# Moving a scale product, an x transposition, one weight group, two bias adds and small products in a decoder kernel

### Which function is being tuned?

```python
def attention(x, wq, wk, wv, wo, bq, bk, bv, bo):      # x is 4 x 256 x 256, 16 heads of 128
    w = codes * jnp.repeat(scales, 32, axis=0)         # each of the four weights, FP4 codes in f32
    q, k, v = x @ wq + bq, x @ wk + bk, x @ wv + bv
    attn = softmax(q @ k.T / sqrt(128))                # per batch and head
    return (attn @ v) @ wo + bo

x = layernorm(x + attention(x, ...))
x = layernorm(x + int8_smoothquant_expert(x, fside, ctx))   # per batch: gate/up, silu, down
logits = clip(x @ gate_w.T, -50, 50); rw = softmax(top_2(logits))
deltas = softmax(expert_atom_weights) @ atoms          # 8 x 2048
weighted = deltas * sigmoid(importance)
contrib = segment_sum((x[:, cols] * (rw @ weighted[top_2])).T, rows)   # mask_idx -> (rows, cols)
x = layernorm(x + x @ W.T + contrib.T)
```

### What does the change do?

Of the three products that spread scales (`spread_first`), the third moves from ahead of the loop to step -2, after the first q and k projections; the transposition of the second x (`turn_x(1)`, with `high_x` and `low_x`) moves from step -1 to the same place, and the third group's `make`, `high` and `lower` follow. The sixth group (c = 5) is prepared in step -1 with the fourth and fifth, where it was in step 0. GpSimd adds the output bias to x (`add_bias`) at the end of steps 0 and 1, behind the low parts of the weights; before, it did that in steps -1 and 0 ahead of them. The 16 small products of the atoms and the 16 of equal indices are issued two to a slot over eight slots, where they were four to a slot over four, and what follows them (the scatter of the table, the loads of it and the split of it) comes four to six slots later.

```diff
--- before.py
+++ after.py
@@ -62,7 +62,7 @@
 
 def prep_step(c):
 
-    return FIRST - 1 if c < 3 else max(c - 5, -1) if c < 8 else c - 6 if c < 32 else c if c < 44 else c + 4
+    return FIRST - 1 if c < 3 else max(c - 6, -1) if c < 6 else c - 5 if c < 8 else c - 6 if c < 32 else c if c < 44 else c + 4
 
 
 def low_step(c):
@@ -118,12 +118,12 @@
 STATS3_AT = [CHAIN_AT[3] + t for t in (24, 48, 78, 108)]
 RSTD3, NORM3, STORE = 1, 4, 5
 
-IDX_TURN, MIX_TURN, ATOMS_MM, SAME_MM = 15, 20, 24, 34
+IDX_TURN, MIX_TURN, ATOMS_MM, SAME_MM = 15, 20, 24, 36
 ZERO_AT, FFN_IN = 12, 24
 WT_AT = [100, 108]
-SCATTER_AT = 51
-RAW_AT = 144
-WALL_AT = 157
+SCATTER_AT = 57
+RAW_AT = 150
+WALL_AT = 161
 
 
 def program(nc, a, out):
@@ -602,18 +602,15 @@
                         power(2, [(t - RSTD3) // 2])
 
             lower(0)
-            lower(2)
             for n in range(FIRST, STEPS + 1):
+                if n == FIRST + 1:
+                    lower(2)
                 for c in range(8, NG):
                     if low_step(c) == n and lowered_by(c) == "pool":
                         lower(c)
                 tail(PER * n)
                 if 0 <= n + 1 < STEPS:
                     normalise(n + 1)
-                if n == -1:
-                    add_bias(0)
-                if n == 0:
-                    add_bias(1)
                 tail(PER * n + 1)
                 tail(PER * n + 2)
                 tail(PER * n + 3)
@@ -621,6 +618,8 @@
                 for c in groups_at(n):
                     if c < 8 and lowered_by(c) == "pool":
                         lower(c)
+                if n in (0, 1):
+                    add_bias(n)
                 if n == 1:
                     pool.dma_start(idx_row[:, :], a["L0_ffn_mask_idx"].rearrange("(a n) -> a n", a=1)
                                    .broadcast_to([P, NS])).then_inc(rows_in, 16)
@@ -913,19 +912,19 @@
                     pe.wait_ge(mix_made, 1)
                     pe.wait_ge(gates_exp, 1)
                     pe.transpose(link_ps[0:ATOMS, 0:EXPERTS], mix, ident[0:EXPERTS, 0:EXPERTS]).then_inc(mix_turned, 1)
-                for quarter in range(4):
-                    if s == ATOMS_MM + quarter:
-                        if quarter == 0:
+                for part8 in range(8):
+                    if s == ATOMS_MM + part8:
+                        if part8 == 0:
                             pe.wait_ge(atoms_in, 16)
                             pe.wait_ge(mix_read, 1)
-                        for t in range(4 * quarter, 4 * quarter + 4):
+                        for t in range(2 * part8, 2 * part8 + 2):
                             last = pe.matmul(link_ps[:, t * EXPERTS:(t + 1) * EXPERTS], atoms_sb[:, t * P:(t + 1) * P],
                                              mix_t, start=True, stop=True)
                         last.then_inc(deltas_made, 1)
-                    if s == SAME_MM + quarter:
-                        if quarter == 0:
+                    if s == SAME_MM + part8:
+                        if part8 == 0:
                             pe.wait_ge(scaled_made, 1)
-                        for t in range(4 * quarter, 4 * quarter + 4):
+                        for t in range(2 * part8, 2 * part8 + 2):
                             last = pe.matmul(link_ps[:, t * EXPERTS:(t + 1) * EXPERTS], same[:, t, :],
                                              scaled[:, t * EXPERTS:(t + 1) * EXPERTS], start=True, stop=True)
                         last.then_inc(sums_made, 1)
@@ -979,13 +978,14 @@
             turn_x(0, flat(score))
             pe.wait_ge(blocks_made, 3)
             pe.wait_ge(blocks_in, 16 * STAGES)
-            for c in range(STAGES):
+            for c in range(2):
                 pe.matmul(first_banks[c], blocks, block_rows[:, c, :], start=True, stop=True).then_inc(spread_first, 1)
             pe.wait_ge(b_in, 48)
             pe.transpose(o_bank[:, 0:3 * HEADS], brow, ident[0:3 * HEADS, 0:3 * HEADS]).then_inc(bias_turned, 1)
             pe.wait_ge(consts, CONSTS)
             for n in range(FIRST, STEPS + 1):
-                if n == -1:
+                if n == FIRST + 1:
+                    pe.matmul(first_banks[2], blocks, block_rows[:, 2, :], start=True, stop=True).then_inc(spread_first, 1)
                     turn_x(1, flat(ptp))
                 if 0 <= n < STEPS:
                     turn_probs(n)
@@ -1221,10 +1221,10 @@
             act.activation(bias[:, 0:HEADS], o_bank[:, 0:HEADS], ACT.Copy, scale=SCALE)
             act.copy(bias[:, HEADS:], o_bank[:, HEADS:3 * HEADS]).then_inc(bias_ready, 1)
             act.wait_ge(bias_ready, 1)
-            high(2)
             for n in range(FIRST, STEPS + 1):
-                if n == -1:
+                if n == FIRST + 1:
                     high_x(1, flat(ptp))
+                    high(2)
                 if 0 <= n < STEPS:
                     high_probs(n)
                 tail(PER * n)
@@ -1476,11 +1476,11 @@
                         then(dve.tensor_tensor(same[:, tiles, :],
                                                idx_row[:, :].rearrange("p (t s) -> p t s", t=NS_TILES)[:, tiles, :],
                                                idx_f[:, tiles].unsqueeze(2).broadcast_to([P, 8, P]), ALU.is_equal))
-                if s == ATOMS_MM + 6:
-                    dve.wait_ge(deltas_made, 4)
+                if s == ATOMS_MM + 10:
+                    dve.wait_ge(deltas_made, 8)
                     dve.tensor_tensor(scaled[:, :], link_ps[:, 0:P], gates[:, :], ALU.mult).then_inc(scaled_made, 1)
-                if s == SAME_MM + 5:
-                    dve.wait_ge(sums_made, 4)
+                if s == SAME_MM + 9:
+                    dve.wait_ge(sums_made, 8)
                     dve.tensor_copy(summed[:, :], link_ps[:, 0:P]).then_inc(summed_made, 1)
                 for half, at in ((0, SAME_MM + 6), (1, SAME_MM + 10)):
                     if s == at:
@@ -1575,10 +1575,10 @@
             make(0)
             make(1)
             lower(1)
-            make(2)
             dve.wait_ge(bias_ready, 1)
             for n in range(FIRST, STEPS + 1):
-                if n == -1:
+                if n == FIRST + 1:
+                    make(2)
                     low_x(1, flat(ptp))
                 if 0 <= n < STEPS:
                     low_probs(n)
```

### What did one profiled run look like?

One profiled execution on the slowest core, in us unless ns is written; L12 is line 12 of the kernel. 1 busy time (PEld: TensorE's weight loads), 2 busy tenths in 40 slices (PEclk: granted clock), 3 DMA queues, 4 the chain that ended last, 5 costly groups with the idle time before them and its releaser, 6 DMA issues.

```text
span 477.0 us, 9065 instructions
## 1 busy us (share of the span) xinstructions
PE 424.3 (89%) x3127; PEld 395.6 (83%) x3127; DVE 343.6 (72%) x792; ACT 293.0 (61%) x760; POOL 251.1 (53%) x326
## 2 busy tenths in 40 slices
PE   5789999899999999999998988999888979894585
PEld 2679899899999999999998978898888868673473
DVE  2367829989888867689788848879777866875434
ACT  2366526576677779978787545877675755443121
POOL 4195324688987966785464531535473325513214
PEclk9999979999999999999999989999999999999668
DMA  4446997355486682005463410154320000000000
GB/s 131 132 107 192 184 152 220 57 122 113 101 100 139 119 272 38 1 7 125 106 124 100 92 19 0 43 100 115 88 88 2 1 1 1 2 22 23 1 23 22
DMA packets 41170, 39.21 MB, mean 82 GB/s; under 512 B 7164, under 2 KB 39644, under 8 KB 40668
## 3 DMA queue, kind: packets, MB, share of 16 engines
q1 hardware_dynamic: 38120, 36.62, 33.5%
q0 software_dynamic: 2624, 1.72, 2.2%
q10 hardware_dynamic: 380, 0.30, 0.3%
HBM read 35.39 MB, written 3.22 MB: 81 GB/s over the span
## 4 chain that ended last, share of the span: by engine, by line
PE 49%; DVE 17%; POOL 10%; ACT 8%; DMA 7%; issue 6%; SPq 2%; ACTq 0%; POOLq 0%; DVEq 0%
PE qk_ps L635 4%; PE ptp L694 4%; POOL prob L493 4%; PE qk_ps L637 4%; PE qk_ps L636 4%; DMA scal<-in_L_attn_wo_scales 3%; DMA table<-summed,place 3%; POOL w_lo L480 3%; PE o_ps L635 2%; PE o_ps L637 2%; PE o_ps L636 2%; PE out_ps L635 2%; DVE qk_lo L1294 2%; PE score L635 2%; PE score L636 2%
## 5 line engine op out<-in xcount | busy, mean ns | idle before, releaser
L493 POOL TENSOR_SCALAR prob<-prob,rinv 128x256 f32<-128x256 f32 x128 | 82.8, 693 | 117.0 <-DVE rinv L1288 116.8
L480 POOL TENSOR_TENSOR w_lo<-code,w_hi 128x512 fp32r<-128x512 f32 x55 | 80.7, 1468 | 33.2 <-ACT w_hi L1032 32.9
L635 PE MATMUL qk_ps<-xt_hi,w_hi 128*128 128x256 f32 x256 | 79.9, 312 | 6.0 <-DVE qk_lo L1294 2.1
L1294 DVE SCALAR_TENSOR_TENSOR qk_lo<-qk_ps,bias,qk_hi 128x256 fp32r<-128x256 f32 x128 | 55.8, 477 | 27.0 <-ACT qk_hi L1063 26.8
L637 PE MATMUL qk_ps<-xt_hi,w_lo 128*128 128x256 f32 x256 | 73.9, 288 | 0.0
L636 PE MATMUL qk_ps<-xt_lo,w_hi 128*128 128x256 f32 x256 | 73.7, 288 | 0.0
L1071 ACT ACTIVATE o_hi<-o_ps,bias 128x256 fp32r<-128x256 f32 x64 | 30.4, 476 | 58.0 <-PE o_ps L637 58.0
L1053 ACT ACTIVATE prob<-score,negmax 128x256 f32<-128x256 f32 x128 | 59.8, 477 | 6.9 <-DVE negmax L1306 6.6
L1063 ACT ACTIVATE qk_hi<-qk_ps,bias 128x256 fp32r<-128x256 f32 x128 | 54.0, 478 | 15.6 <-PE qk_ps L637 15.6
L635 PEld LDWEIGHTS qk_ps<-xt_hi,w_hi 128*128 128x128 f32 x256 | 50.2, 196 | 7.7 <-DVE qk_lo L1294 3.4
L1306 DVE TENSOR_REDUCE negmax<-score 128x2 f32<-128x512 f32 x64 | 43.6, 682 | 11.2 <-PE score L637 10.9
(11 more groups left out here) (298 smaller groups left out, 1289.3 us busy)
## 6 DMA issues: line engine op xcount, KB each, us to landing
code<-in_L_attn_wq_codes SPq DMA_DIRECT2D x14, 256.0 KB, 2.6
code<-in_L_attn_wv_codes SPq DMA_DIRECT2D x14, 256.0 KB, 2.6
code<-in_L_attn_wo_codes SPq DMA_DIRECT2D x14, 256.0 KB, 2.8
scal<-in_L_attn_wo_scales SPq DMA_DIRECT2D x56, 64.0 KB, 2.6
scal<-in_L_attn_wq_scales SPq DMA_DIRECT2D x52, 64.0 KB, 3.6
code<-in_L_attn_wk_codes SPq DMA_DIRECT2D x13, 256.0 KB, 2.8
scal<-in_L_attn_wk_scales SPq DMA_DIRECT2D x52, 64.0 KB, 4.3
scal<-in_L_attn_wv_scales SPq DMA_DIRECT2D x52, 64.0 KB, 3.5
```

The lines of the kernel that those rows point to most:

```text
L480: pool.tensor_tensor(weights(c, w_lo_sb), code[c % STAGES][:, :], weights(c, w_hi_sb).bitcast(F32), ALU.subtract).then_inc(w_lo["pool"], 1)
L493: pool.tensor_scalar(prob[n % 2][:, q, :], prob[n % 2][:, q, :], rinv[n % 2][:, q:q + 1], 1.0, ALU.mult, ALU.mult).then_inc(prob_made, 1)
L635: pe.matmul(dst, lh, rh, start=start, stop=False)
L1294: dve.scalar_tensor_tensor(qk_lo[n % 2][:, m, :], qk_ps[:, m, :], bias[:, at:at + 1], qk_hi[n % 2][:, m, :].bitcast(F32), ALU.add, ALU.sub ...
```

### What were the times without the change?

| what | value |
|---|---|
| time, median of 3 runs | 478.9 us (476.91 to 479.55) |
| the profiled execution, its own time | 478.8 us |
| span of the profiled execution | 477.0 us |
| TensorE (PE) busy | 424.3 us, 89% |
| VectorE (DVE) busy | 343.6 us, 72% |
| ScalarE (ACT) busy | 293.0 us, 61% |
| GpSimd (POOL) busy | 251.1 us, 53% |

### What was expected?

The prediction took the start as a chain through small waits and TensorE as busy nearly all the time from 92 us; 478.9 - 1.2 (start) - 0.3 (small products) = 477.4 us, range 474.5 to 480.3.

### What happened to the run time?

Slower: a run takes 1.7% more time than it did.

The changed kernel takes 484.61 us (median of 4 runs, 484.11 to 487.79). The kernel before, with a fourth run beside the three above, has a median of 477.9 us (474.06 to 479.55). The ratio is 1.0166, 95% interval 1.0088 to 1.0244: slower by 1.7%, where 477.4 us was forecast. In the two profiled executions the spans are 477.0 and 483.2 us.

What follows compares the result with a forecast made beforehand.

Steps and rivals of the forecast that it cites:

- about 0.3 us, either way: Small products in pairs and the scatter one step later: 0.3 us either way, taken as a gain in the sum.
- The small products keep their number and total; in pairs they push less at a time.: Atoms' and equal-index products, two to a slot: same work, less pushed at a time, about 0.3 us either way.
- Moved work in the middle should cost little.: Middle of the kernel: moved work costs little, argued from TensorE busy 87.38 of 88 us from 92 us on.
- What the start saves should reach the end.: Whole kernel: time saved at the start, 1.2 us in all, should shorten the total.
- The start: TensorE's idle time at 15 us overfilled by 0.9 us, the next wait gone, the fifth projection near 32.2 us.: Start: moved work fills a 1.92 us gap, a 1.40 us wait goes; fifth projection near 32.2 us, not 33.39.
- the forecast 1.2: Start up to the fifth q and k projection: 1.2 us saved in all, including 1.0 us from the filled gap.
- The way to the slower side that was named: VectorE stands 3 us or more behind the sixth group's DMA, pushing all steps: about 481.5 us; slower by over 0.5%: 0.18.

### Why was the prediction wrong?

The forecast was 477.4 us with a range of 474.5 to 480.3; the changed kernel took 484.61 us, 1.7% more than before (ratio 1.0166, 1.0088 to 1.0244). A gain at the start was there, in part. What failed is the step that made the moved small products worth "about 0.3 us, either way", which the sum then took as a gain, with no row behind it. With only these products put in pairs and moved, and what follows them, the kernel before went from 476.95 to 486.61 us (ratio 1.0216, interval 1.0141 to 1.0291): a loss of about 10 us in place of the term of 0.3.

Below, a step is an attention step, and how late it is in a trace is read from the start of its `pt_lo` against the kernel before.

**The main cause.** The `scaled` values and the 16 products of equal indices were moved across a point that VectorE, and TensorE behind it, cannot pass before 70 to 72 us: VectorE's product for the twelfth weight group, whose scales arrive late behind the 2 MB zeroing of the table. Before, `scaled` (66.69 us) and two of the four groups of products lay ahead of that point and filled TensorE's time up to it; now they all lie behind it (`scaled` at 74.86 us). Two kernels that differ only in these places, all products in fours, took 486.15 us with them behind it (1.0217, interval 1.017 to 1.0264) and 480.08 us with `scaled` and three of the four groups ahead of it (1.0076, interval 1.0035 to 1.0117). With the zeroing one step later, the late scales are those of the next group, at 76.39 us, behind nearly all of this work, and the changed kernel took 477.7 us (1.0015, interval 0.9972 to 1.0057).

**How it costs so much.** Mostly by TensorE's clock. In the traces of five variants with the work behind the point (one of them with `scaled` and one pair ahead of it), TensorE stood idle for 3.6 to 5.6 us, and the granted clock was then 1.2 GHz for 13.7 us, in which the products and all projections took twice their time. The Trainium skill ("TensorE: Matmul & The Clock Gate", section "HAM oscillation — how this bites in real kernels") describes the same pattern, a wait for a DMA after which the next matmuls run at the low clock; these five traces agree. In the kernel that took 486.15 us, ten products of zeros put into this idle time kept the clock at 2.4 GHz: step 7 came 1.27 us behind the kernel before and not 6.63, and the median was 482.58 us, with more work in it. By the times alone the two intervals still touch (1.0037 to 1.0194 and 1.017 to 1.0264); it is the traces that show it.

In the profiled run of the changed kernel itself the clock fell earlier, at 53.8 us, after VectorE had stood 4.26 us for the tenth group's scales and TensorE 1.78 us for `mix_t` behind that. It stayed down for 23.9 us, until 5.5 us behind the point. That the 1.78 us caused the fall is not shown, as the clock also fell in traces without such a gap. Both ways end alike: step 7 was 6.29 us late in this trace and 5.5 to 6.9 us in the other five.

**"The small products keep their number and total; in pairs they push less at a time."** The number is right and the conclusion is not. Where the products stood against another engine's wait for a DMA counted, not how many there were in a slot: with the places of the changed kernel, fours took 486.15 us and pairs 484.61. The prediction showed a row of TensorE's stretch from 92 us on, busy for 87.38 of 88 us, and none of 50 to 92 us, where the moved work stands. In that stretch the chain of waits of the kernel before has 15.87 us of DMA for the twelfth group's scales.

**"Moved work in the middle should cost little."** Something is also lost behind the point, in steps 7 to 11. They take 21.1 us with the old places of all small work and 23.6 in four traces with the new ones, in which these steps ran at full clock, so 2.5 us more. One suspect is the marking of duplicates on VectorE, which moved by two slots and so to other slots within a step. Put back into its old slots of a step, one step later, steps 7 to 11 took 22.2 us; the time, 483.11 us, is not to be told from 484.61. So 1.4 us came back in one trace, and the cause of these 2.5 us stays open.

**"What the start saves should reach the end."** It does not. With the new start and all small work in its old slots the kernel took 479.49 us (1.0024, interval 0.9987 to 1.0061), no gain that can be measured. Its trace is 1.71 us ahead at step 3 and 0.14 at step 5. In between TensorE was at 1.2 GHz for 10.2 us, not 6.8 as before, which makes 1.7 us by estimate (half of the 3.4 us more). At step 6 it is 1.68 us ahead again, at step 7 0.39; the reason stays open. Two variants of the changed kernel that kept the full clock up to the point were 5.3 and 5.4 us ahead at step 5 and 0.8 at step 6, as TensorE then stood 5.6 and 5.5 us at the point.

**The start: TensorE's idle time at 15 us overfilled by 0.9 us, the next wait gone, the fifth projection near 32.2 us.** This mechanism was right: the second projection started at 17.81 us and not 17.00, the wait before the third was gone, and the 1.84 us wait for the sixth group's low part too. The third projection started at 23.29 us in both kernels, though, and not 1.0 us earlier: TensorE's records of 256 columns start every 0.21 us, the pace of 1.2 GHz, up to 19.9 us in the kernel before and up to 23.0 us in the kernel after, and every 0.12 us behind that (the granted clock of the profile reads full in both). These 3 us more at half rate make 1.5 us by estimate. The fourth started at 28.26 us, 1.4 us late, behind a wait of 1.50 us for GpSimd's `prob`. The fifth started at 32.91 us, 0.5 us early and not 1.2; but it then ran at full clock, where the kernel before was at 1.2 GHz from 33.7 to 37.1 us behind that wait. How long TensorE runs at the low clock was no term of the sum in either place. That the trace is 1.96 us ahead at step 3, more than the forecast 1.2, is in this part luck.

**The way to the slower side that was named**, VectorE standing 3 us for the sixth group's scales, did not happen: its product at 26.64 us followed at once. VectorE stood for scales, but for those of the tenth and twelfth groups, 25 and 45 us later.

What stays open: the other three runs of the changed kernel (484.11 to 487.79 us) have no trace, so how often each of the two ways to the low clock is taken is not known. The tail from step 63 on differs between the traces, from 2.9 us shorter to 1.5 us longer than in the kernel before, for reasons that stay open; so a lag at step 11 is not the difference of the whole time.

### What carries over to other kernels?

Find the points that no engine can pass early, here a late DMA behind a bulk write, and ask of each piece of moved work on which side of them it ends up; a slot number does not say so. Here work ahead of such a point shortened TensorE's wait at it (1.49 us and not 4.41), and the same work behind it was paid at half clock. A head start may end in a longer wait at that point; the new start alone gained nothing that can be measured. Look at what makes the point late, too: one step more before the zeroing took the whole 1.7% away.

### What did the runs show of the hardware that was not expected?

TensorE's clock can fall without an idle gap. The kernel before was at 1.2 GHz from 57.6 to 64.4 us while the records show TensorE busy for the whole of 44 to 60 us, with the atoms' products in fours, 8 columns wide, from 52.9 us on. In five further traces with these fours the same stretch had 6.8 to 10.2 us at 1.2 GHz, in three of them without any idle time from 44 us on; with the pairs, four of five traces had none there. The full clock here was of no use by itself: in three of these four traces TensorE then stood 3.8 to 5.6 us at the point.

A product of 8 columns is not cheap, and it follows the clock. Four of them (8 records) take 0.95 us at full clock and 1.71 us at 1.2 GHz, that is 0.12 and 0.21 us a record. A record of 256 columns takes as much from start to start: 0.12 us at full clock (95.02 us and on in the kernel after) and 0.21 us at 1.2 GHz (61.36, 61.57, 61.78 us).

A small VectorE operation can be held up by GpSimd. The last step of the marking, `place`, took 0.17 us before, with GpSimd idle. In the kernel after it took 1.21 us, beside a low part on GpSimd that ended at the same moment (98.8 us):

```profile
97.54 1.27 POOL L480 TENSOR_TENSOR w_lo<-code,w_hi 128x512 fp32r<-128x512 f32 x1
...
97.62 1.21 DVE L1498 TENSOR_TENSOR place<-place_f,idx_f 128x16 uint32<-128x16 f32 x1
...
98.76 0.86 DVE L1294 SCALAR_TENSOR_TENSOR qk_lo<-qk_ps,bias,qk_hi 128x256 fp32r<-128x256 f32 x2
...
99.77 0.35 PE L634 MATMUL qk_ps<-xt_hi,w_hi 128*128 128x256 f32 x1 [1.49 <-DVE qk_lo L1294]
```

VectorE's low part of q and k follows behind it, and TensorE waits 1.49 us for that. All eight traces with the marking in these slots have 1.21 us for `place` and 6.36 to 6.38 us for steps 8 to 9; the two with its old slots have 0.17 us and 4.21 to 4.22 us. With the marking four slots later `place` took 0.18 us again, but steps 8 to 9 took 6.81 us: there GpSimd's two `prob` products took 2.35 us beside VectorE's `earlier`, and 1.29 us in the kernel after. The Trainium skill ("SBUF — State Buffer", section "SBUF: two separate sides") says that GpSimd and a VectorE operation with two SBUF inputs share a port pair as an exclusive lock, held for the whole instruction. `place` has two such inputs, and the rows agree: it started 0.08 us behind the low part and ended with it.
